# Four tensor_scalar instructions for one scalar_tensor_tensor: the marks of edge tiles in the first and the last layer of a graph network

## The chip, the cores and the metric

The kernel runs on one core of a Trainium2 chip. The metric is the device time of one execution in microseconds (us), as a median over runs. TensorE (PE), VectorE (DVE), ScalarE (ACT), GpSimd (POOL) and SyncE (SP) each run their own queue of instructions and wait for one another through semaphores.

## What is computed

Four graph layers over 3125 nodes of 128 features and 100000 edges, each layer with a layer norm and a residual sum around it. The edges come sorted by destination. The parts that the change touches are the segment sums of the first layer (two steps of attention) and of the last one (relations):

```python
edge_index = jnp.stack([src, dst])
h = jnp.maximum(_layernorm(x), 0.0)
x = x + _L0_gnn_ref(h, edge_index, ...)       # first layer
...                                           # L1 (GRU over weighted means), L2 (four gated steps)
h = jnp.maximum(_layernorm(x), 0.0)
x = x + _L3_gnn_ref(h, edge_index, edge_type_16, ...)   # last layer

def _L0_gnn_ref(...):
    for _ in range(2):
        edge_feat = jnp.concatenate([h[src], h[dst]], axis=-1)
        messages = _mlp2(edge_feat, msg_W1, msg_b1, msg_W2, msg_b2)
        att = jax.nn.sigmoid(_mlp2(edge_feat, att_W1, att_b1, att_W2, att_b2))
        aggregated = jax.ops.segment_sum(messages * att, dst, num_segments=num_nodes)
        ...

def _L3_gnn_ref(...):
    xW = jnp.einsum('ni,rio->rno', x, W)
    msg = xW[edge_type, src] * deg_inv[dst][:, None]
    return jax.ops.segment_sum(msg, dst, num_segments=num_nodes) + x @ self_loop
```

## The kernel before

The sorted edges are cut into tiles of 128 edges, one edge to a partition, and four tiles make a quad; there are 202 quads. A segment sum is done on TensorE: for each tile a 128x128 matrix `mark` holds a one where edge e (partition) goes to node n (column) of the tile's window of nodes, and the matmul of `mark` with the tile's message rows adds them to the right rows of PSUM. VectorE builds `mark` by comparing `k.tile_no[:, 0:P]`, which holds the numbers 0 to 127 along each row, with the edge's place in its window, `words[:, tile, D_LOC]`, one number a partition.

The first layer runs `attention_pass` twice (a loop of the program over two steps). It is written out quad by quad, and works as a pipeline over five queues:

- SP copies the tiles' places to `locs` (L1704).
- GpSimd gathers for each quad the four tiles' rows of the source nodes into `ring` (L1716, four indirect DMAs a quad). `ring` has 7 quads; a gather waits until TensorE is done with the quad that had the place (`s_done`).
- VectorE makes for quad g, in this order: `spread` of quad g+4 (L1725, the transposed marks by which TensorE expands a window's node rows to edges), `mark` of quad g (L1736, after `s_done` of quad g-6), then, when the gather has landed and the expanded destination rows are there (`s_part`), the sum of both (L1743, four instructions) and the four attention dots (L1747).
- TensorE expands the destination rows of quad g+4 into PSUM (`expand`, L1792, LAG = 4 quads ahead), and adds quad g's messages and attention weights (L1812, L1814).
- ScalarE copies the expanded rows of quad g+4 from PSUM to `part` (`keep`, L1760), and makes of quad g the sigmoid (L1773) and the scaled messages (L1777).

So `part`, and with it VectorE's sum, is four quads ahead of the messages. TensorE waits for the first instruction of a quad's mark by `s_mark`, which the quad's mark raises once.

The last layer runs `last_pass`, whose quads go through a loop of the program with eight quads to a body (L1571): GpSimd gathers (L1597, RING = 8 quads), VectorE makes the mark of a quad when TensorE is done with the quad eight before (L1608), and TensorE waits for mark and gather and adds four tiles (L1648). There VectorE has no other work than the marks.

In both passes the mark of a quad is one `scalar_tensor_tensor` over 128x512 elements, whose two inputs are broadcasts of `tile_no` and of the four places:

```python
eng.scalar_tensor_tensor(mark[:, g % MARK, :, :], k.tile_no[:, 0:P].unsqueeze(1).to_broadcast([P, QUAD, P]), 0.0,
                         words[:, g * QUAD:(g + 1) * QUAD, D_LOC].unsqueeze(2).to_broadcast([P, QUAD, P]),
                         ALU.add, ALU.is_equal).then_inc(s_mark, 1)
```

Of the kernel before, what the change touches and what calls it, by code (L numbers as in the profile page):

```python
# [10 lines left out]
P = 128  # L11
# [6 lines left out]
QUAD = 4  # L18
# [10 lines left out]
D_LOC, D_SRC, D_T16, D_ROW = 0, 1, 2, 4  # L29
# [1521 lines left out]
def last_pass(k, own, rows, loop, out):  # L1551

    nc = k.nc
    RING = 8
    body = QUAD * RING
    bodies, rest = divmod(NQUADS, RING)
    words, where = k.by_dst, k.where
    ring = k.sb("ring", [P, RING * QUAD, D], F32, own)  # L1560
    mark = k.sb("mark", [P, RING, QUAD, P], F32, own)
    stage = k.sb("stage", [P, RING * QUAD], I32, own)
    s_full = [k.sem(f"s_full{q}") for q in range(RING)]
    s_staged, s_mark, s_done, s_go = (k.sem(x) for x in ("s_staged", "s_mark", "s_done", "s_go"))
    s_mm, s_out, s_x, s_dve = (k.sem(x) for x in ("s_mm", "s_out", "s_x", "s_dve"))
    index = lambda t0, n: words[:, bass.ds(t0, n), D_T16]
    FREE = NB

    def every(eng, quad):

        with eng.Fori(0, bodies) as i:  # L1571
            for q in range(RING):
                quad(i, q)
        for q in range(rest):
            quad(bodies, q)

    with nc.Block() as block:
        @block.scalar
        def _(eng):
            for q in range(RING):  # L1580
                eng.activation(stage[:, q * QUAD:(q + 1) * QUAD], index(q * QUAD, QUAD), ACT.Copy).then_inc(s_staged, 1)  # L1581
            with eng.Fori(0, bodies) as i:
                for q in range(RING):

                    eng.wait_ge(s_full[q], i * (16 * QUAD) + 16 * QUAD)
                    eng.activation(stage[:, q * QUAD:(q + 1) * QUAD], index(i * body + body + q * QUAD, QUAD),  # L1586
                                   ACT.Copy).then_inc(s_staged, 1)

        @block.gpsimd
        def _(eng):  # L1590
            def quad(i, q):
                eng.wait_ge(s_staged, i * RING + q + 1)  # L1592

                eng.wait_ge(s_done, i * RING + q + 1)
                eng.sem_inc(s_go, 1)  # L1595
                for t in range(q * QUAD, (q + 1) * QUAD):
                    eng.indirect_dma_start(ring[:, t, :], None, rows,  # L1597
                                           bass.IndirectOffsetOnAxis(stage[:, t:t + 1], 0)).then_inc(s_full[q], 16)
            every(eng, quad)
            for q in range(RING):  # L1600
                eng.wait_ge(s_full[q], (bodies + (q < rest)) * 16 * QUAD)

        @block.vector
        def _(eng):
            def quad(i, q):
                at = i * body + q * QUAD
                eng.wait_ge(s_done, i * RING + q + 1)
                eng.scalar_tensor_tensor(mark[:, q, :, :], k.tile_no[:, 0:P].unsqueeze(1).to_broadcast([P, QUAD, P]), 0.0,  # L1608
                                         words[:, bass.ds(at, QUAD), D_LOC].unsqueeze(2).to_broadcast([P, QUAD, P]),
                                         ALU.add, ALU.is_equal).then_inc(s_mark, 1)  # L1610

            c = Count(eng, s_dve)
            c.step(eng.tensor_scalar(k.deg[:, :], k.deg[:, :], 1.0, None, ALU.max))
            c.step(eng.reciprocal(k.deg[:, :], k.deg[:, :]))
            for b, c0, n, w0, wn in banks():
                x = k.x[:, w0:w0 + wn, :]
                eng.wait_ge(s_mm, b + 1)
                eng.tensor_tensor(x, x, k.ps[:, FREE, 0:n].rearrange("p (w d) -> p w d", d=D), ALU.add).then_inc(s_x, 1)  # L1618
            every(eng, quad)

            eng.wait_ge(s_done, RING + NQUADS)
            eng.wait_ge(s_x, NB)
            for b, c0, n, w0, wn in banks():
                for j in range(wn):
                    x = k.x[:, w0 + j, :]
                    last = eng.scalar_tensor_tensor(x, k.ps[:, b, j * P:(j + 1) * P], k.deg[:, w0 + j:w0 + j + 1], x,  # L1626
                                                    ALU.mult, ALU.add)
                last.then_inc(s_x, 1)

        @block.tensor  # L1630
        def _(eng):
            eng.sem_inc(s_done, RING)
            open_banks(k, eng)
            for b, c0, n, w0, wn in banks():
                if b:
                    eng.wait_ge(s_x, b)
                for j in range(wn):
                    last = eng.matmul(k.ps[:, FREE, j * P:(j + 1) * P], k.hT[:, c0 + j * P:c0 + (j + 1) * P], loop[:, :],  # L1638
                                      start=True, stop=True)
                last.then_inc(s_mm, 1)  # L1640
            tiles = Where(k, eng, where)

            def quad(i, q):
                cols, _ = tiles.load(i * RING + q)
                eng.wait_ge(s_mark, i * RING + q + 1)
                eng.wait_ge(s_full[q], i * (16 * QUAD) + 16 * QUAD)
                for j in range(QUAD):
                    last = eng.matmul(k.psf[:, bass.ds(cols[j], P)], mark[:, q, j, :], ring[:, q * QUAD + j, :], start=False,  # L1648
                                      stop=False, skip_group_check=True)
                last.then_inc(s_done, 1)  # L1650
            every(eng, quad)

        @block.sync
        def _(eng):
            for b, c0, n, w0, wn in banks():
                eng.wait_ge(s_x, NB + b + 1)
                if w0 + wn < NW:
                    eng.dma_start(out[c0:c0 + n, :].rearrange("(w p) d -> p w d", p=P), k.x[:, w0:w0 + wn, :]).then_inc(s_out, 16)
                else:
                    eng.dma_start(out[c0:N, :], k.x[0:TAIL, w0, :]).then_inc(s_out, 16)  # L1660
            eng.wait_ge(s_out, 16 * NB)
    k.end_phase()
# [8 lines left out]
def attention_pass(k, own, rows, here, w_att, b_att):  # L1671
# [4 lines left out]
    RING, PARTS, SPREAD, MARK, LOCS, LAG = 7, 5, 6, 6, 4, 4  # L1676
# [3 lines left out]
    mark = k.sb("mark", [P, MARK, QUAD, P], F32, own)  # L1680
# [8 lines left out]
    s_staged, s_mark, s_done, s_go = (k.sem(x) for x in ("s_staged", "s_mark", "s_done", "s_go"))  # L1689
# [3 lines left out]
    words = k.by_dst  # L1693
# [4 lines left out]
    with nc.Block() as block:  # L1698
# [20 lines left out]
        @block.vector  # L1719
        def _(eng):  # L1720
            def spread_quad(g):
                eng.wait_ge(s_locs[g % LOCS], 16 * (g // LOCS + 1))
                if g >= SPREAD:
                    eng.wait_ge(s_exp, 2 * (g - SPREAD + 1))
                eng.tensor_scalar(spread[:, g % SPREAD, :], locs[:, g % LOCS, :], k.lane[:, 0:1], None, ALU.is_equal)\  # L1725
                   .then_inc(s_spread, 1)

            eng.memset(att[:, :, 1], 1.0).then_inc(s_set, 1)
            for g in range(LAG):
                spread_quad(g)  # L1730
            for g in range(NQUADS):
                if g + LAG < NQUADS:
                    spread_quad(g + LAG)
                if g >= MARK:
                    eng.wait_ge(s_done, g - MARK + 1)
                eng.scalar_tensor_tensor(mark[:, g % MARK, :, :], k.tile_no[:, 0:P].unsqueeze(1).to_broadcast([P, QUAD, P]), 0.0,  # L1736
                                         words[:, g * QUAD:(g + 1) * QUAD, D_LOC].unsqueeze(2).to_broadcast([P, QUAD, P]),
                                         ALU.add, ALU.is_equal).then_inc(s_mark, 1)
                eng.wait_ge(s_full[g % RING], landed(g))
                eng.wait_ge(s_part, 2 * g + 2)  # L1740
                for j in range(QUAD):
                    row = ring[:, g % RING * QUAD + j, :]
                    last = eng.scalar_tensor_tensor(row, row, 1.0, part[:, g % PARTS, j, :], ALU.mult, ALU.add)  # L1743
                last.then_inc(s_add, 1)
                eng.wait_ge(s_add, g + 1)
                for t in range(g % RING * QUAD, (g % RING + 1) * QUAD):
                    eng.scalar_tensor_tensor(ring[:, t, D:W2], ring[:, t, D:W2], 0.0, w_att[:, :], ALU.max, ALU.mult,  # L1747
                                             accum_out=dot[:, t:t + 1]).then_inc(s_dot, 1)
# [534 lines left out]
```

## Time and profile before

| what | value |
|---|---|
| median of 3 runs | 7367.22 us (7360.61 to 7370.43) |
| the profiled execution's own time | 7360.71 us |
| its span, first to last instruction | 7359.0 us |
| mean granted TensorE clock | 0.834 of 2.4 GHz |

The span is what the views of the profile divide; some 2 us of the execution lie around it. Windows of time are given in us from the span's start. A group of instructions is read as: line, engine, operation, what it writes <- what it reads, shapes, count, then busy time and mean length of one, then the idle time of the engine just before them and what ended it. "issue" stands for waits of which the profile shows no end, "remote" for waits on a semaphore that was raised by nothing the profile shows just then.

### The profile page before, as it was taken

To read this page: it belongs to the slowest core of one execution; us is meant where nothing else is said; L and a number is where in the kernel's file an instruction comes from. 1 tells how busy PE (TensorE), PEld (TensorE's weight loads), DVE (VectorE), ACT (ScalarE), POOL (GpSimd) and SP (SyncE) were. 2 spreads that over 40 slices of the span, in tenths; PEclk is the share of its full clock that TensorE was granted. 3 is DMA by queue.
4 is the path that set the end of the run, shared out by engine and by line. 5 is a ranking of instruction groups with operands and counts; after the bars stand their busy time and mean duration, and the time that the engine had idled before them with its cause. 6 is when DMAs were issued, how large, how long until landed. Compare 5 with 4: busy or idle time off the path is not lost. (4 is left out here: it accounts for less than half of the span.)

```text
span 7359.0 us, 90128 instructions
## 1 busy us (share of the span) xinstructions
PE 5271.6 (72%) x29013; PEld 3606.0 (49%) x29017; DVE 3072.4 (42%) x8102; ACT 2024.5 (28%) x4993; POOL 2446.9 (33%) x2457
## 2 busy tenths in 40 slices
PE   3557757777677777677779899999999996333333
PEld 2345536666666566666654344444444443222332
DVE  6889955555554455555556321212112123111111
ACT  2039944444444344444420200101001012000000
POOL 0000016666664566666600000000000002666666
PEclk7669978888888788888889899999999998555555
DMA  1039963333332333333348255453554524111112
GB/s 55 1 124 328 328 191 104 105 107 103 106 105 68 112 105 104 104 104 105 102 159 296 90 194 190 140 196 134 195 194 135 194 101 160 46 46 46 46 45 50
DMA packets 413679, 941.12 MB, mean 128 GB/s; under 512 B 61345, under 2 KB 270422, under 8 KB 403158
## 3 DMA queue, kind: packets, MB, share of 16 engines
q1 hardware_dynamic: 309846, 670.81, 27.3%
q0 software_dynamic: 103424, 264.92, 12.8%
q8 instruction: 249, 4.08, 0.2%
q14 instruction: 160, 1.31, 0.1%
HBM read 730.94 MB, written 204.56 MB: 127 GB/s over the span
## 5 line engine op out<-in xcount | busy, mean ns | idle before, releaser
L1716 POOL DMA_INDIRECT ring<-rows,stage x1616 | 1661.5, 1028 | 1549.7 <-issue 880.6
L1597 POOL DMA_INDIRECT ring<-rows,stage x808 | 775.3, 960 | 2865.2 <-ACT stage L1581 2484.9
L1792 PE MATMUL ps<-here,spread 128*128 x3232 | 1114.4, 476 | 721.4 <-issue 366.3
L1303 PE MATMUL ps<-strip,trans_part 128*128 128x512 f16 (+1 forms) x8232 | 1606.9, 356 | 23.7 <-DVE trans_part L1228 23.7
L1303 PEld LDWEIGHTS ps<-strip,trans_part 128*128 128x128 bf16 x8232 | 756.6, 98 | 928.7 <-issue 78.0
L1792 PEld LDWEIGHTS ps<-here,spread 128*128 128x128 f32 x3232 | 664.6, 228 | 852.5 <-issue 761.7
L1743 DVE SCALAR_TENSOR_TENSOR ring<-ring,dst_part 128x256 f32<-128x256 f32 x1616 | 579.7, 421 | 1167.8 <-ACT dst_part L1760 706.1
L1648 PE MATMUL ps<-ring,mark 128*128 128x128 f32 x1616 | 417.3, 411 | 702.5 <-issue 471.5
L1760 ACT ACTIVATE dst_part<-ps 128x512 f32<-128x512 f32 x808 | 482.5, 597 | 1448.4 <-remote 665.2
L1812 PE MATMUL ps<-ring,mark 128*128 128x128 f32 x3232 | 777.0, 331 | 1.5 <-ACT ring L1777 1.4
L1648 PEld LDWEIGHTS ps<-ring,mark 128*128 128x128 f32 x1616 | 337.1, 293 | 782.8 <-issue 782.2
L1812 PEld LDWEIGHTS ps<-ring,mark 128*128 128x128 f32 x3232 | 651.2, 224 | 69.7 <-issue 3.0
L1814 PEld LDWEIGHTS ps<-att,mark 128*128 128x128 f32 x3232 | 575.7, 223 | 0.0
L1220 DVE TENSOR_TENSOR trans<-ps,be 128x512 f32<-128x512 f32 x96 | 66.4, 691 | 1186.4 <-PE ps L1293 1186.4
L1777 ACT ACTIVATE ring<-ring,att 128x128 f32<-128x128 f32 x1616 | 554.5, 392 | 13.1
L1608 DVE SCALAR_TENSOR_TENSOR mark<-tile_no,by_dst 128x512 f32<-128x512 f32 x202 | 134.2, 698 | 961.9 <-remote 728.8
L1814 PE MATMUL ps<-att,mark 128*128 128x2 f32 x3232 | 505.0, 226 | 0.0
L1261 ACT ACTIVATE trans_part<-trans 128x512 bf16<-128x512 f32 x100 | 62.9, 629 | 1429.1 <-DVE trans L1220 1366.9
L1747 DVE SCALAR_TENSOR_TENSOR ring<-ring,w_att 128x128 f32<-128x128 f32 x1616 | 377.1, 288 | 13.8
L1586 ACT ACTIVATE stage<-by_dst 128x4 int32 x200 | 41.6, 208 | 1106.3 <-DMA ring<-rows,stage 1077.4
L872 ACT ACTIVATE piece<-ps 128x1024 f16<-128x1024 f32 x375 | 303.1, 889 | 24.2 <-PE ps L836 24.2
L2118 PE MATMUL ps<-sheet,h 128*128 128x512 f32 (+1 forms) x700 | 271.1, 550 | 9.1 <-DMA sheet<-ahead 9.1
(316 smaller groups left out, 5042.8 us busy)
## 6 DMA issues: line engine op xcount, KB each, us to landing
strip<-adj SPq DMA_DIRECT2D x392, 800.0 KB, 4.3
adj<-piece SPq DMA_DIRECT2D x120, 640.0 KB, 4.0
locs<-loc_rows SPq DMA_DIRECT2D x404, 128.0 KB
ahead<-ahead_piece SPq DMA_DIRECT2D x125, 320.0 KB, 4.2
back<-back_piece SPq DMA_DIRECT2D x125, 320.0 KB, 4.5
sheet<-ahead SPq DMA_DIRECT2D x25, 1600.0 KB, 8.5
sheet<-back SPq DMA_DIRECT2D x25, 1600.0 KB, 7.7
ring<-rows,stage POOLq DMA_INDIRECT x2424
```

What stands on the lines that cost most here:

```text
L872: eng.activation(piece[:, g % PIECES, :, unit[0] * P:(unit[0] + size) * P].rearrange("p t (e c) -> p t e c", c=HN), psf[:, n % 2 * 2 * BAN ...
L1303: last = eng.matmul(k.ps[:, b, 0:cols], part[:, (step * NW + w) % TABLES, m, t * D:(t + 1) * D], strip[:, at % RING, c0:c0 + cols], start= ...
L1597: eng.indirect_dma_start(ring[:, t, :], None, rows, bass.IndirectOffsetOnAxis(stage[:, t:t + 1], 0)).then_inc(s_full[q], 16)
L1648: last = eng.matmul(k.psf[:, bass.ds(cols[j], P)], mark[:, q, j, :], ring[:, q * QUAD + j, :], start=False, stop=False, skip_group_check=True)
L1716: eng.indirect_dma_start(ring[:, t, :], None, rows, bass.IndirectOffsetOnAxis(stage[:, t:t + 1], 0)).then_inc(s_full[g % RING], 16)
L1743: last = eng.scalar_tensor_tensor(row, row, 1.0, part[:, g % PARTS, j, :], ALU.mult, ALU.add)
L1747: eng.scalar_tensor_tensor(ring[:, t, D:W2], ring[:, t, D:W2], 0.0, w_att[:, :], ALU.max, ALU.mult, accum_out=dot[:, t:t + 1]).then_inc(s_ ...
L1760: eng.activation(part[:, g % PARTS, 2 * pair:2 * pair + 2, :], hid, ACT.Copy).then_inc(s_part, 1)
L1777: eng.activation(ring[:, t, 0:D], ring[:, t, 0:D], ACT.Relu, scale=att[:, t, 0:1]).then_inc(s_msg, 1)
L1792: last = eng.matmul(hid[:, j, :], spread[:, g % SPREAD, t * P:(t + 1) * P], here[:, bass.ds(cols[t] * 2, W2)], start=True, stop=True)
L1812: eng.matmul(k.psf[:, bass.ds(now[j], D)], mark[:, g % MARK, j, :], ring[:, t, 0:D], start=False, stop=False, skip_group_check=True)
L1814: done = eng.matmul(k.psf[:, bass.ds(scalar[j], 2)], mark[:, g % MARK, j, :], att[:, t, :], start=False, stop=False, skip_group_check=True)
```

## The change

Each quad's mark is made by four `tensor_scalar` instructions, one a tile of 128x128, that compare `tile_no` with the tile's place as a scalar of each partition. The last one of the four raises `s_mark`, so that the number of semaphore updates and their values stay. The waits ahead of the mark stay too.

```diff
             def quad(i, q):
                 at = i * body + q * QUAD
                 eng.wait_ge(s_done, i * RING + q + 1)
-                eng.scalar_tensor_tensor(mark[:, q, :, :], k.tile_no[:, 0:P].unsqueeze(1).to_broadcast([P, QUAD, P]), 0.0,
-                                         words[:, bass.ds(at, QUAD), D_LOC].unsqueeze(2).to_broadcast([P, QUAD, P]),
-                                         ALU.add, ALU.is_equal).then_inc(s_mark, 1)
+                for j in range(QUAD):
+                    last = eng.tensor_scalar(mark[:, q, j, :], k.tile_no[:, 0:P], words[:, bass.ds(at + j, 1), D_LOC], None,
+                                             ALU.is_equal)
+                last.then_inc(s_mark, 1)
...
                 if g >= MARK:
                     eng.wait_ge(s_done, g - MARK + 1)
-                eng.scalar_tensor_tensor(mark[:, g % MARK, :, :], k.tile_no[:, 0:P].unsqueeze(1).to_broadcast([P, QUAD, P]), 0.0,
-                                         words[:, g * QUAD:(g + 1) * QUAD, D_LOC].unsqueeze(2).to_broadcast([P, QUAD, P]),
-                                         ALU.add, ALU.is_equal).then_inc(s_mark, 1)
+                for j in range(QUAD):
+                    last = eng.tensor_scalar(mark[:, g % MARK, j, :], k.tile_no[:, 0:P],
+                                             words[:, g * QUAD + j:g * QUAD + j + 1, D_LOC], None, ALU.is_equal)
+                last.then_inc(s_mark, 1)
```

On VectorE, in a quad of the first layer's `attention_pass` (a row is an instruction, or as many as its x says; in brackets the semaphores that it waits for), before:

```order
L1725 TENSOR_SCALAR spread<-locs,lane 128x512 [waits s_exp,s_locs2]
L1736 SCALAR_TENSOR_TENSOR mark<-tile_no,by_dst 128x512 [waits s_done]
L1743 SCALAR_TENSOR_TENSOR ring<-ring,dst_part 128x256 [waits s_part,s_full6]
L1743 SCALAR_TENSOR_TENSOR ring<-ring,dst_part 128x256 x3
L1747 SCALAR_TENSOR_TENSOR ring,dot<-ring,w_att 128x128 [waits s_add]
L1747 SCALAR_TENSOR_TENSOR ring,dot<-ring,w_att 128x128 x3
```

And the same quad in the changed kernel, whose lines lie one or two further down:

```order
L1726 TENSOR_SCALAR spread<-locs,lane 128x512 [waits s_exp,s_locs2]
L1738 TENSOR_SCALAR mark<-tile_no,by_dst 128x128 [waits s_done]
L1738 TENSOR_SCALAR mark<-tile_no,by_dst 128x128 x3
L1745 SCALAR_TENSOR_TENSOR ring<-ring,dst_part 128x256 [waits s_part,s_full6]
L1745 SCALAR_TENSOR_TENSOR ring<-ring,dst_part 128x256 x3
L1749 SCALAR_TENSOR_TENSOR ring,dot<-ring,w_att 128x128 [waits s_add]
L1749 SCALAR_TENSOR_TENSOR ring,dot<-ring,w_att 128x128 x3
```

Between the spread and the sum there stand four instructions where there was one; nothing has changed its place or its semaphores.

On VectorE, at the start of the loop body of the last layer's `last_pass`, before (ISA and REGISTER_ALU are instructions on registers, which the engine's sequencer does):

```order
L1571 UNCONDITIONAL_BRANCH
L1571 ISA
L1608 ISA [waits s_done]
L1608 SCALAR_TENSOR_TENSOR mark<-tile_no,by_dst 128x512
L1607 REGISTER_ALU
```

And in the changed kernel:

```order
L1571 ISA
L1609 ISA [waits s_done]
L1609 TENSOR_SCALAR mark<-tile_no,by_dst 128x128
L1609 ISA
L1609 TENSOR_SCALAR mark<-tile_no,by_dst 128x128
L1609 ISA
L1609 TENSOR_SCALAR mark<-tile_no,by_dst 128x128
L1609 ISA
L1609 TENSOR_SCALAR mark<-tile_no,by_dst 128x128
L1607 REGISTER_ALU
```

A quad now has four register instructions and four comparisons in place of one of each, since each tile's place is addressed by a register. The queues of the other engines have the same instructions in the same order as before.

## Rows read from the trace of the kernel before

**Rows 1.** The page's first part: span, busy time and instructions of each engine.

```profile
span 7359.0 us, 90128 instructions
PE 5271.6 (72%) x29013; PEld 3606.0 (49%) x29017; DVE 3072.4 (42%) x8102; ACT 2024.5 (28%) x4993; POOL 2446.9 (33%) x2457
```

**Rows 2.** Stages: length, busy PE, PEld, DVE, ACT, POOL, clock, DMA, GB/s.

```profile
1060.00:2340.00 1280.00, 917.59 (x4791) 816.46 (x4790) 686.55 (x2819) 550.84 (x1598) 832.75 (x808) 0.84 0.37 104
2423.00:3710.00 1287.00, 926.56 (x4819) 826.91 (x4818) 686.61 (x2828) 555.42 (x1610) 828.33 (x808) 0.84 0.37 104
6181.00:7343.00 1162.00, 425.41 (x1647) 342.45 (x1646) 138.59 (x209) 41.58 (x200) 775.29 (x808) 0.55 0.18 46
```

**Rows 3.** Groups of the attention pass on VectorE and ScalarE, whole span.

```profile
L1743 DVE SCALAR_TENSOR_TENSOR ring<-ring,dst_part 128x256 f32<-128x256 f32 x1616 | 579.7, 421 | 1167.8 <-ACT dst_part L1760 706.1 <-issue 458.1 <-DMA ring<-rows,stage 3.6
L1760 ACT ACTIVATE dst_part<-ps 128x512 f32<-128x512 f32 x808 | 482.5, 597 | 1448.4 <-remote 665.2 <-PE ps L1792 645.6 <-issue 137.6
L1736 DVE SCALAR_TENSOR_TENSOR mark<-tile_no,by_dst 128x512 f32<-128x512 f32 x404 | 274.5, 679 | 0.9 <-issue 0.9
L1725 DVE TENSOR_SCALAR spread<-locs,lane 128x512 f32<-128x512 bf16 x404 | 204.2, 506 | 9.6 <-DMA locs<-loc_rows 9.2 <-issue 0.4
```

**Rows 4.** Waits in the first step, 1070 to 2360: total us, times, longest.

```profile
ACT dst_part L1760 <- remote: 335.9, 88, 8.6
ACT dst_part L1760 <- PE ps L1792: 323.2, 267, 2.6
PE ps L1792 <- ACT dst_part L1760: 171.8, 73, 5.8
```

**Rows 5.** The attention pass's mark alone: min/median/max ns, who waited for it.

```profile
L1736 DVE SCALAR_TENSOR_TENSOR mark<-tile_no,by_dst x404: 671/682/726, 1066.7 to 3701.9; 128x512 f32<-128x512 f32 x135
...
who waited for it (us, times):
busy tenths in 40 slices 0000001111110011111100000000000000000000
```

**Rows 6.** VectorE in a quick quad: start, length, instruction, idle before it.

```profile
1502.69 0.67 DVE L1736 SCALAR_TENSOR_TENSOR mark<-tile_no,by_dst 128x512 f32<-128x512 f32 x1
1503.81 1.46 DVE L1743 SCALAR_TENSOR_TENSOR ring<-ring,dst_part 128x256 f32<-128x256 f32 x4 [0.45 <-ACT dst_part L1760]
```

**Rows 7.** VectorE's other tensor_scalar instructions over 128x128.

```profile
98.43 2.84 DVE L1431 TENSOR_SCALAR h<-h,stat 128x128 f32<-128x128 f32 x14
L1431 DVE TENSOR_SCALAR h<-h,stat x100: 277/279/291, 98.4 to 6084.1; 128x128 f32<-128x128 f32 x100
L1882 DVE TENSOR_SCALAR mean_wide<-ones,mean x1: 286/286/286, 1027.2 to 1027.2; 128x128 f32<-128x128 f32 x1
```

**Rows 8.** The last layer's mark: group, waits, five in a row, register instructions.

```profile
L1608 DVE SCALAR_TENSOR_TENSOR mark<-tile_no,by_dst 128x512 f32<-128x512 f32 x202 | 134.2, 698 | 961.9 <-remote 728.8 <-issue 128.9 <-PE ps L1648 103.9
PE ps L1648 <- DVE mark L1608: 5.6, 4, 4.0
6536.82 3.19 DVE L1608 SCALAR_TENSOR_TENSOR mark<-tile_no,by_dst 128x512 f32<-128x512 f32 x5 [9.87 <-remote]
L1608 DVEq FUSED_REGOPS  x200: 69/69/76, 6227.8 to 7295.1; - x100
```

**Rows 9.** GpSimd's gathers of both passes, and who waited for the first layer's.

```profile
L1716 POOL DMA_INDIRECT ring<-rows,stage x1616 | 1661.5, 1028 | 1549.7 <-issue 880.6 <-ACT stage L1753 668.8 <-PE ps L1814 0.3
L1716 POOL DMA_INDIRECT ring<-rows,stage x1616: 940/952/1466, 1060.7 to 3695.2; - x180
  DVE ring L1743: 11.8, 6
L1597 POOL DMA_INDIRECT ring<-rows,stage x808: 938/944/3753, 6181.0 to 7335.8; - x162
L1597 POOL DMA_INDIRECT ring<-rows,stage x808 | 775.3, 960 | 2865.2 <-ACT stage L1581 2484.9 <-issue 378.9 <-PE ps L1648 0.9
```

**Rows 10.** GpSimd's gather that starts while the mark of rows 6 runs.

```profile
1502.82 1.36 POOL L1716 DMA_INDIRECT ring<-rows,stage  x1 [0.30 <-issue]
```

## The prediction

> **What bounds the kernel now.** I read the page's first part, then the stages, then who waits for whom in the two stages that the change touches. No engine is busy all of the span; TensorE has 72%, VectorE 42% [rows 1]. So what counts is the limit of each stage. The two attention steps take 1280 and 1287 us, the last pass 1162 us [rows 2], together 3729 of 7359 us; the rest of the program has none of the changed instructions.
>
> In an attention step a quad takes 1280 / 202 = 6.34 us, of which VectorE is busy 686.55 / 202 = 3.40 us. The reader should see in [rows 3] that VectorE's idle time, 1167.8 us, lies nearly all ahead of L1743, the sum that needs the copied expansion, and that its largest named end is ScalarE's copy L1760 (706.1 us). Of the rest, 458.1 us have no end that the profile shows; the gather is named for 3.6 us. ScalarE's copy in turn waits for TensorE's expansion: 323.2 us in one step named so, and 335.9 us under "remote", which is the same semaphore raised later than the expansion's recorded end; and TensorE waits 171.8 us for the copy [rows 4]. So the first layer runs at the pace of a ring between TensorE and ScalarE, with TensorE's signals often late. VectorE follows it: when the copy ends it sums, dots, spreads, marks, and waits again. The mark is at the tail of that run, ahead of an idle time of 1167.8 / 404 = 2.89 us a quad, and in both steps no engine is listed as having waited for it [rows 5].
>
> In the last pass a quad takes 1162 / 202 = 5.75 us. GpSimd needs four gathers of 0.94 us with 0.30 us between them [rows 9, 10], 4.96 us, so it sets the pace for most of the stage; the rest is time in which it waits too. VectorE is busy 138.59 us of the 1162 and idle 961.9 us ahead of the marks, and TensorE waited for a mark 5.6 us in four places [rows 8].
>
> **The change, part by part.** *Removed:* 404 + 202 marks of 679 and 698 ns [rows 3, 8].
>
> *Added in the first layer:* four tensor_scalar over 128x128 with a scalar of each partition. The trace has the same form in L1431: 279 ns each, and 14 in a row take 2.84 us, so one starts (2.84 - 0.28) / 13 = 0.197 us after another; a single one with one operation, L1882, takes 286 ns [rows 7]. Four in a row take 3 x 0.197 + 0.28 = 0.87 us, against 0.68 us: +0.19 us a quad, +77 us of VectorE's time over 404 quads. Bounds: if nothing overlaps, 4 x 0.286 = 1.14 us, +0.46 us a quad; if the four cost no more than one tensor_scalar over 512 elements, the spread's 0.51 us, -0.17 us a quad [rows 3, 7]. I take 0.87 us, from the row with the same form in a row. All of it lies in the idle 2.89 us ahead of L1743. The cover is not even: in a quick quad only 0.45 us are left between mark and sum [rows 6], which is still more than 0.19 us and equals the upper bound. If a sum came late by that much, the next things late would be the dots, but ScalarE needs those four quads later, some 4 x 6.34 = 25 us, so a late sum costs nothing by itself. On the path: 0 us. If the cover were gone: +77 us.
>
> *Added in the last pass:* the same four, each behind a register instruction of 69 ns [rows 8]. Five old marks in a row took 3.19 us, 0.64 us each. A new mark takes between 0.87 us and 4 x (0.286 + 0.069) = 1.42 us; I take 1.1 us, in the middle, as no row has the pair. That is +0.5 us a quad, 93 us over 202, of a quad's 5.75 us of which VectorE uses 0.69. Marks are made as soon as the quad eight before is done, while the gather for the same place has only then begun and takes 5 us, so the gather ends the wait. On the path: 0; at most, if the 5.6 us for which TensorE waited doubled, +6 us.
>
> *What VectorE's instructions do to GpSimd:* the gather that began 0.13 us after a mark took 1.36 us against a median of 0.95 [rows 9, 10]. In the last pass, where the mark is VectorE's only work, the mean gather is 960 ns against a median of 944: 808 x 16 ns = 13 us in all [rows 9]. In the first layer the mean is 1028 ns; 1616 x (1028 - 944) = 136 us come from all of VectorE's work together. Four instructions of 0.2 us should hold a gather for the rest of one of them, not for 0.41 us. In the last pass I take half of the 13 us back, -6 us (bounds: 13 us gained, 48 us lost, below). In the first layer VectorE waited for gathers 11.8 us, 6 times [rows 9], so a shorter gather gains at most that; I take 0.
>
> The Trainium skill's "SBUF — State Buffer" (section "SBUF: two separate sides") speaks against the change: GpSimd's only port pair is the second pair of VectorE; an instruction with two SBUF inputs shuts out only a GpSimd operation that reads, while a single-input one in a two-port mode shuts it out altogether, also from writing descriptors. The old mark is of the first kind, and the gather of 1.36 us agrees with it. The new mark would be of the second. By that page gathers would be held more often than now. No row here shows a chain of such instructions beside gathers.
>
> The sum: 7360.7 us, the profiled execution's own time (span 7359.0 us and some 2 around it), + 0 + 0 - 6 = 7355. The median of the runs is 6.5 us above that execution, so I forecast 7361 us, no change that can be told: 0.2% of this kernel, 15 us, is about what a measurement can tell from none.
>
> **The rivals.** *VectorE is on the path of the first layer:* +77 us, 7444 us. For it: 0.45 us of slack in a quick quad [rows 6]. Against: 2.89 us of idle time in the mean and an empty list of who waited [rows 3, 5]. It decides only if the quads' mean came near VectorE's 3.40 us plus its waits.
>
> *The whole chain of four holds GpSimd (slower):* place, the gathers of the last pass, where GpSimd sets the pace. If the chain of 0.87 us holds a gather that begins in it until its end, one gather in every 1.25 us gives a chance of 0.87 / 1.25 = 0.7 and a mean wait of 0.43 us, 0.30 us a quad, 61 us over 202, against 13 us now: +48 us, 7415 us. It decides from the point where GpSimd's 4.96 us plus the wait exceed what TensorE leaves it. For it: GpSimd is the pacemaker there and its gathers were held by marks. Against: the sums L1743 are four in a row too, and the gathers' median in the first layer is only 8 ns above that of the last pass [rows 9]. The page above makes this case, with the two-port lock as its reason.
>
> *GpSimd paces the first layer and gets faster:* half of the 136 us as the marks' share, and 13 us in the last pass, -81 us, 7286 us. For it: GpSimd is busy 832.75 of 1280 us and its gaps are 0.30 us each. Against: only 11.8 us of VectorE's waits end at a gather, and GpSimd itself waits, 880.6 us, of which 1616 x 0.30 = 485 us are those gaps [rows 9].
>
> *The change shifts the late signals of TensorE:* these took 335.9 us in one step [rows 4], and nothing in the profile says what sets them. A tenth of both steps' would be some 65 us to either side; I take 30 us, 7337 or 7397 us.
>
> **How the numbers follow.** No change: 0.60. VectorE on the path: 0.05. GpSimd held: 0.12. GpSimd faster: 0.07. Late signals moved: 0.08 faster, 0.08 slower. So faster by over 0.2%: 0.15; within: 0.60; slower: 0.25. The predicted time is that of the first case. Its own range is 7350 to 7376 us. The range for 8 in 10 reaches to the shifted signals below and to the held gathers above, 7335 to 7415 us, and leaves out the two rare cases.
>
> **What would show it.** Right: the marks of the first layer at about 0.28 us each, VectorE's busy time up by 77 + 93 us at most; L1743's (now L1745's) idle time down by about as much as the marks grew, still ended by ScalarE's copy; the attention steps 1280 to 1290 us; no engine waiting for the marks; gathers of the last pass at a mean of about 0.95 us. Wrong: TensorE waiting for L1738 or L1609; gathers with a mean over 1.0 us in the last pass, or that stage longer than 1180 us; or steps shorter by tens of us with gathers' mean near 0.95 us in the first layer.

## The result, and the profile after

The changed kernel takes 7419.97 us (8 runs, 7414.80 to 7431.02) against 7365.41 us for the kernel before beside it (8 runs): a ratio of 1.0076, 95% interval 1.0065 to 1.0087, 55 us slower. The forecast was 7361 us, no change; the range ended at 7415 us.

The page's first part, then the three stages (columns as in [rows 2]):

```profile
span 7415.0 us, 92546 instructions
PE 5283.4 (71%) x29013; PEld 3607.3 (49%) x29017; DVE 3187.5 (43%) x9920; ACT 2023.6 (27%) x4993; POOL 2378.9 (32%) x2457
```

```profile
1060.00:2365.00 1305.00, 927.78 (x4775) 825.21 (x4774) 722.60 (x3417) 548.51 (x1588) 799.60 (x808) 0.82 0.37 102
2448.00:3763.00 1315.00, 926.72 (x4818) 825.72 (x4819) 727.68 (x3435) 555.27 (x1614) 800.48 (x808) 0.82 0.37 102
6232.00:7400.00 1168.00, 430.21 (x1664) 338.18 (x1662) 174.83 (x815) 41.58 (x200) 768.65 (x808) 0.57 0.18 45
```

Against [rows 2] the attention steps are 25 and 28 us longer and the last pass 6 us; their granted clock fell from 0.84 to 0.82. The groups that answer to [rows 3, 8, 9]:

```profile
L1745 DVE SCALAR_TENSOR_TENSOR ring<-ring,dst_part 128x256 f32<-128x256 f32 x1616 | 579.4, 421 | 1117.4 <-ACT dst_part L1762 796.7 <-issue 318.8 <-DMA ring<-rows,stage 1.8
L1762 ACT ACTIVATE dst_part<-ps 128x512 f32<-128x512 f32 x808 | 482.7, 597 | 1503.0 <-remote 709.6 <-PE ps L1794 572.5 <-issue 221.0
L1738 DVE TENSOR_SCALAR mark<-tile_no,by_dst 128x128 f32<-128x128 f32 x1616 | 357.3, 285 | 8.3 <-issue 8.1
L1717 POOL DMA_INDIRECT ring<-rows,stage x1616 | 1600.1, 990 | 1667.0 <-issue 977.8 <-ACT stage L1755 666.4 <-PE ps L1816 22.7
L1609 DVE TENSOR_SCALAR mark<-tile_no,by_dst 128x128 f32<-128x128 f32 x808 | 170.4, 297 | 943.6 <-remote 711.5 <-issue 117.7 <-PE ps L1649 113.5
L1597 POOL DMA_INDIRECT ring<-rows,stage x808 | 768.7, 951 | 2876.9 <-ACT stage L1581 2480.1 <-issue 395.6 <-PE ps L1649 0.6
```

VectorE still has 1117 us of idle time ahead of its sums (1167.8 before), and no engine is listed as having waited for L1738:

```profile
L1738 DVE TENSOR_SCALAR mark<-tile_no,by_dst x1616: 267/278/423, 1066.9 to 3756.7; 128x128 f32<-128x128 f32 x180
its engine sat idle before it (us, times) until:
  issue: 8.1, 10
who waited for it (us, times):
busy tenths in 40 slices 0000001111111111111100000000000000000000
```

The gathers became shorter in both passes. What grew is ScalarE's idle time ahead of the copy of the expansion: 1448.4 to 1503.0 us. Within it the part named for TensorE fell (645.6 to 572.5 us), and "remote" (665.2 to 709.6 us) and "issue" (137.6 to 221.0 us) grew. The waits of the first step, beside [rows 4]; the last line is from the kernel before, to compare with the one above it:

```profile
ACT dst_part L1762 <- remote: 355.2, 83, 6.9
ACT dst_part L1762 <- PE ps L1794: 279.9, 246, 2.6
PE ps L1794 <- ACT dst_part L1762: 190.6, 73, 5.9
ACT dst_part L1762 <- issue: 108.6, 73, 9.9
ACT dst_part L1760 <- issue: 56.5, 47, 3.5
```

One such wait in the timeline, TensorE, ScalarE and VectorE (start, length, instruction, count, idle before it), and the clock around it (columns as in [rows 2]):

```profile
1859.96 1.12 PE L1794 MATMUL ps<-here,spread 128*128 x4
1860.08 0.86 DVE L1738 TENSOR_SCALAR mark<-tile_no,by_dst 128x128 f32<-128x128 f32 x4
1861.59 0.28 PE L1816 MATMUL ps<-att,mark 128*128 128x2 f32 x2
1866.92 0.60 ACT L1762 ACTIVATE dst_part<-ps 128x512 f32<-128x512 f32 x1 [6.53 <-remote]
1867.62 1.43 DVE L1745 SCALAR_TENSOR_TENSOR ring<-ring,dst_part 128x256 f32<-128x256 f32 x4 [6.68 <-ACT dst_part L1762]
1867.72 1.64 PE L1794 MATMUL ps<-here,spread 128*128 x3 [5.85 <-ACT dst_part L1762]
```

```profile
1850.00:1861.00 11.00, 8.61 (x53) 7.78 (x54) 8.65 (x43) 5.86 (x18) 7.33 (x8) 1.00 0.38 110
1867.00:1873.00 6.00, 5.28 (x17) 4.56 (x17) 3.57 (x17) 2.67 (x8) 4.04 (x4) 0.50 0.28 80
```

The expansion's record ends at 1861.08, but the copy that needs only its signal starts at 1866.92, 5.8 us late. From 1861.9 on all three engines stand idle; the four marks were done at 1860.94. After the wait the granted clock is 0.50, TensorE's lower level (1.2 GHz): three records take 1.64 us where four took 1.12. I call a copy late by its start less the recorded end of its expansion, where ScalarE was idle. The profile's ends of matmuls are modelled, so a late signal may also stand for an expansion that itself ran late. Of 808 copies 42 were late by over 4 us before, 201 us together, and 57 after the change, 279 us together. Late by over 0.3 us were fewer (265 before, 235 after), in all 635 and 661 us: half of the 53 us by which the two steps grew.

### The profile page after: what moved, and what is told of

It is laid out like the page before. It is cut to its first block and busy times, and to the rows that moved or that the text cites. A ratio compares the mean times of both kernels' runs of the same rounds, so it can differ in the third digit from the quotient of the medians.

```text
span 7415.0 us, 92546 instructions
## 1 busy us (share of the span) xinstructions
PE 5283.4 (71%) x29013; PEld 3607.3 (49%) x29017; DVE 3187.5 (43%) x9920; ACT 2023.6 (27%) x4993; POOL 2378.9 (32%) x2457
## 5 line engine op out<-in xcount | busy, mean ns | idle before, releaser
L1717 POOL DMA_INDIRECT ring<-rows,stage x1616 | 1600.1, 990 | 1667.0 <-issue 977.8
L1597 POOL DMA_INDIRECT ring<-rows,stage x808 | 768.7, 951 | 2876.9 <-ACT stage L1581 2480.1
L1745 DVE SCALAR_TENSOR_TENSOR ring<-ring,dst_part 128x256 f32<-128x256 f32 x1616 | 579.4, 421 | 1117.4 <-ACT dst_part L1762 796.7
L1762 ACT ACTIVATE dst_part<-ps 128x512 f32<-128x512 f32 x808 | 482.7, 597 | 1503.0 <-remote 709.6
L1609 DVE TENSOR_SCALAR mark<-tile_no,by_dst 128x128 f32<-128x128 f32 x808 | 170.4, 297 | 943.6 <-remote 711.5
L1738 DVE TENSOR_SCALAR mark<-tile_no,by_dst 128x128 f32<-128x128 f32 x1616 | 357.3, 285 | 8.3 <-issue 8.1
```

The lines of the kernel that those rows point to most:

```text
L1597: eng.indirect_dma_start(ring[:, t, :], None, rows, bass.IndirectOffsetOnAxis(stage[:, t:t + 1], 0)).then_inc(s_full[q], 16)
L1717: eng.indirect_dma_start(ring[:, t, :], None, rows, bass.IndirectOffsetOnAxis(stage[:, t:t + 1], 0)).then_inc(s_full[g % RING], 16)
L1738: last = eng.tensor_scalar(mark[:, g % MARK, j, :], k.tile_no[:, 0:P], words[:, g * QUAD + j:g * QUAD + j + 1, D_LOC], None, ALU.is_equal)
L1762: eng.activation(part[:, g % PARTS, 2 * pair:2 * pair + 2, :], hid, ACT.Copy).then_inc(s_part, 1)
```

## The experiments

"us" is the median less that of the kernel before among the same runs, "gather" the mean of one in the attention pass, "late" the copies late by over 4 us, "clock" that of the two steps. e1 to e4 ran beside one set of runs of the kernel before, and so did e5 to e8, e9 to e12, e13 to e16, and e17 with e18. Lines moved, so a group has another number in each kernel.

| run | us | ratio, 95% interval | gather ns | late | clock |
|---|---|---|---|---|---|
| changed kernel | +55 | 1.0076 (1.0065 to 1.0087) | 990 | 57 | 0.82, 0.82 |
| e1 attention part alone | +26 | 1.0035 (1.0021 to 1.0049) | 987 | 57 | 0.82, 0.84 |
| e2 four of the old kind | +29 | 1.0034 (1.0022 to 1.0046) | 987 | 58 | 0.83, 0.83 |
| e3 three small more | +4 | 1.0005 (0.9996 to 1.0014) | 1023 | 33 | 0.84, 0.85 |
| e4 one more | -2 | 0.9997 (0.9988 to 1.0006) | 1024 | 28 | 0.85, 0.85 |
| e5 changed again | +59 | 1.0077 (1.0064 to 1.0090) | 990 | 63 | 0.82, 0.84 |
| e6 changed, and a long one | +49 | 1.0063 (1.0051 to 1.0075) | 1084 | 46 | 0.80, 0.80 |
| e7 changed, more increments | +104 | 1.0140 (1.0125 to 1.0154) | 980 | 65 | 0.81, 0.82 |
| e8 before, more increments | +62 | 1.0078 (1.0065 to 1.0091) | 1015 | 70 | 0.82, 0.83 |
| e9 before, zeros | +50 | 1.0053 (1.0034 to 1.0071) | 1031 | 50 | 0.88, 0.89 |
| e10 changed, zeros | +110 | 1.0148 (1.0131 to 1.0164) | 989 | 93 | 0.87, 0.88 |
| e11 before, twice the zeros | +130 | 1.0175 (1.0158 to 1.0192) | 1023 | 48 | 0.92, 0.92 |
| e12 last pass alone | +6 | 1.0009 (0.9999 to 1.0018) | 1024 | 46 | 0.83, 0.85 |
| e13 before, no wait for TensorE | +64 | 1.0086 (1.0068 to 1.0104) | 996 | 24 | 0.81, 0.83 |
| e14 changed, no wait for TensorE | +158 | 1.0216 (1.0199 to 1.0233) | 979 | 67 | 0.80, 0.78 |
| e15 long, four behind it | +9 | 1.0013 (1.0003 to 1.0022) | 1034 | 40 | 0.84, 0.84 |
| e16 attention part again | +29 | 1.0051 (1.0030 to 1.0071) | 986 | 63 | 0.83, 0.84 |
| e17 four, long behind them | +35 | 1.0047 (1.0030 to 1.0064) | 1073 | 53 | 0.82, 0.81 |
| e18 changed, third | +30 | 1.0036 (1.0024 to 1.0049) | 987 | 68 | 0.84, 0.84 |

**Which part, and is it time, number or kind?** e1 is the attention pass's half of the diff. In e2 its mark is

```diff
+for j in range(QUAD):
+    t = g * QUAD + j
+    last = eng.scalar_tensor_tensor(mark[:, g % MARK, j, :], k.tile_no[:, 0:P], 0.0,
+                                    words[:, t:t + 1, D_LOC].to_broadcast([P, P]), ALU.add, ALU.is_equal)
```

and e3 and e4 add work behind the old mark:

```diff
+for j in range(3):                                                        # e3
+    eng.tensor_scalar(pad[:, j:j + 1], k.lane[:, 0:1], k.lane[:, 0:1], None, ALU.is_equal)
+eng.scalar_tensor_tensor(pad[:, :], k.tile_no[:, 0:P], 0.0,               # e4
+                         k.lane[:, 0:1].to_broadcast([P, P]), ALU.add, ALU.is_equal)
```

> The new marks in the attention pass alone; the last pass keeps its old mark. In the changed kernel the two attention steps were 25 and 28 us longer and the last pass about 6 us. All theories that put the loss into the attention steps expect 7408 to 7420 us here (+43 to +54 us against before). If the loss came from the last pass or from chance between two programs, 7360 to 7375 us. Three theories on the cause are kept apart by the next kernels. A, time: VectorE is busy 0.2 us longer a quad, and that delays the ring of TensorE and ScalarE although no wait is listed. B, number: three more instructions a quad. C, kind: a tensor_scalar of one SBUF input, whatever its number and time, takes something from TensorE or ScalarE that a scalar_tensor_tensor leaves.

> The attention pass's mark as four scalar_tensor_tensor over 128x128, of the old kind but in the new number. About 0.25 us from one to the next, so 0.9 to 1.1 us a mark, 0.25 to 0.4 us a quad more than before. A (time) expects at least the loss of the changed kernel, +50 to +110 us. B (number) expects the same loss as the changed kernel's attention steps, +45 to +55 us. C (kind) expects 7360 to 7375 us, no loss.

> The old mark, and behind it three tensor_scalar over 128x1 into a scratch tile that nobody reads: three more instructions a quad as in the change, each some 0.06 to 0.1 us, so 0.1 to 0.2 us a quad. B (number) expects +45 to +55 us. A (time) expects half of that to all of it, +25 to +55 us. C (kind, and the data that it moves) expects no loss, 7360 to 7375 us.

> The old mark, and behind it one scalar_tensor_tensor over 128x128 into a scratch tile: some 0.2 to 0.29 us a quad more, as much as the change adds or more, by one instruction. A (time) expects +50 to +75 us. B (number) expects a third of the changed kernel's loss, +15 to +18 us. C (kind) expects no loss, 7360 to 7375 us.

Number fell: e3 has the change's three more a quad and lost nothing that can be told. So did time: e4 adds one instruction of 282 ns a quad, more than the 0.18 us that the change adds. And kind: e2 loses as e1. What e1 and e2 share is that the long mark is gone and the gathers are shorter.

**Do shorter gathers cost?** e6 puts a long dead instruction behind the four marks, e7 and e8 one line ahead of each gather:

```diff
+eng.scalar_tensor_tensor(pad[:, :, :], k.tile_no[:, 0:P].unsqueeze(1).to_broadcast([P, QUAD, P]), 0.0,   # e6
+                         words[:, g * QUAD:(g + 1) * QUAD, D_LOC].unsqueeze(2).to_broadcast([P, QUAD, P]),
+                         ALU.add, ALU.is_equal)
+eng.sem_inc(s_go, 1)                                                                                     # e7, e8
```

> The changed kernel itself, so that it stands beside the next three on one chip. The attention pass's part measured alone was +26 us on another chip, where the kernel before took 7321 us and not 7365. With the last pass's part on top all theories expect +25 to +60 us here, a ratio of 1.0035 to 1.008.

> The changed kernel, and in the attention pass, behind the four marks, one scalar_tensor_tensor over 128x512 of the old mark's form and length, into a scratch tile of bytes that nobody reads: 0.68 us a quad more of VectorE. In the runs so far the kernels that lost 26 to 29 us were those whose gathers became shorter (mean 987 ns against 1023 to 1028), and the two that kept the long mark lost nothing, although they too added 0.28 to 0.45 us of VectorE a quad. Theory G, the gathers' pace: the old mark held a gather now and then, and without it GpSimd runs ahead and TensorE's ring pays. G expects a gather mean of 1015 ns or more here and the attention steps back at the length of before, so 25 us or more below the changed kernel of this call, in spite of VectorE's 275 us more. Theory N, the four instructions by themselves (they write the mark in four pieces, or take VectorE 0.2 us longer): the loss stays or grows, 0 to +60 us on the changed kernel.

> The changed kernel, and in the attention pass one more increment of a semaphore that nobody waits for ahead of each gather on GpSimd, some 0.03 to 0.1 us each, 0.1 to 0.4 us a quad. VectorE as in the changed kernel. G (a faster GpSimd costs) expects 15 to 50 us below the changed kernel. N expects no gain, 0 to +20 us on the changed kernel.

> The kernel before with the same increments ahead of the gathers. G, if slower gathers help in general, expects a gain, 5 to 30 us below the kernel before; G, if the old mark's hold already gave all there is, expects the same time within 10 us. N expects no gain, 0 to +20 us.

My theory G fell. In e6 the gathers are longer than before and the loss stays (10 us less than e5). The increments did not do what I meant: the gathers were no longer (980 and 1015 ns), yet both kernels lost 44 and 62 us more. So the steps react to GpSimd's queue too, and in no simple direction.

**Is it the clock?** e9 to e11 add matmuls of zeros ahead of TensorE's wait in `expand`; e12 is the last pass's half of the diff.

```diff
+for _ in range(2):                                                        # 4 in e11
+    eng.matmul(k.ps[:, 0, :], k.none[:, 0:P], k.none[:, :], start=False, stop=False, skip_group_check=True)
```

> The kernel before, and in the attention pass two matmuls of zeros over 128x512 (bf16, added to an accumulator bank, which they leave as it is) ahead of TensorE's wait for each pair's copy: four a quad, some 0.85 us of TensorE at its upper level of 2.4 GHz. Theory K, the clock: late signals and the loss of the change are one thing, TensorE at its lower level of 1.2 GHz. The ring runs a few quick quads (4.5 us, 3.9 at best) in which TensorE waits for ScalarE, then the granted clock is 0.5 for a while and quads take 7 to 10 us; the marks' timing only shifts how the two alternate. K expects that TensorE, kept at work where it waited, stays at 2.4 GHz for most of the steps: granted clock 0.95 or more there, steps below 1150 us instead of 1275, in all 7100 us or less, and the late copies nearly gone. Theory P, a port or memory that VectorE's and GpSimd's instructions share with TensorE: the extra matmuls only add to the ring, +100 us or more (404 times 0.43 to 0.85 us at the least).

> The changed kernel with the same four matmuls of zeros a quad. K expects the time of the kernel before with them, within 20 us, since with the clock held up nothing is left for the marks to shift: the attention steps then differ by less than 10 us in all, against 50 to 55. P expects the changed kernel's loss to stay, +40 to +60 us on the kernel before with the matmuls.

> The kernel before with four matmuls of zeros ahead of each pair's wait, eight a quad, 1.7 us of TensorE at 2.4 GHz. TensorE's own work is some 3.1 us a quad there, so 4.8 us with them, below GpSimd's 5.25 us. K expects steps of about 202 times 5.3 to 5.6 us, 1070 to 1130 us, if the clock stays up, and about the same as with two; P expects twice the loss of the kernel with two.

> The new marks in the last pass alone, on the kernel before. The stage of the last pass took 1150 to 1167 us in all runs so far, with the old mark in one of the long ones too, so the new mark there is worth little: 0 to +10 us on the kernel before. If the two parts of the change add up, this is +25 us, the difference between the whole change (+55 to +60) and the attention pass's part measured alone on another chip (+26).

K fell. The two steps of e9:

```profile
1060.00:2378.00 1318.00, 1017.54 (x5501) 836.27 (x5602) 684.34 (x2821) 551.54 (x1602) 831.10 (x808) 0.88 0.36 102
2471.00:3770.00 1299.00, 1000.29 (x5491) 828.18 (x5589) 684.40 (x2817) 550.81 (x1595) 831.18 (x805) 0.89 0.37 102
```

The clock rose from 0.84 to 0.88 and the steps still grew by about 38 and 12 us. Copies late by over 0.3 us did not become fewer (265 before, 294 here), and the changed kernel lost its 60 us on top (e10 less e9). In e11 the clock came to 0.92, still with 240 such copies, and the loss came to 130 us; the 0.95 that K counted on was not reached. So a higher clock did not remove the late signals, and in the timeline the clock is lower behind one, not ahead of it. e12 has the last pass's part: +6 us, hardly told from none.

**GpSimd's wait, and the order on VectorE.** In e13 and e14 ScalarE writes a quad's list only when TensorE is done with the place, and GpSimd drops its own wait and increment:

```diff
-if g >= RING:
-    eng.wait_ge(s_done, g - RING + 1)
-eng.sem_inc(s_go, 1)
...
-if g + RING < NQUADS:                           # ScalarE, ahead of the sigmoid
-    eng.wait_ge(s_full[g % RING], landed(g))
-    fetch_list(g + RING)
...
+if j == 1 and g and g - 1 + RING < NQUADS:      # ScalarE, behind its first copy
+    eng.wait_ge(s_full[(g - 1) % RING], landed(g - 1))
+    eng.wait_ge(s_done, g)
+    fetch_list(g - 1 + RING)
```

e15 has, behind the old mark that stays in use, four dead short ones; e17 has the same four ahead of it:

```diff
+for j in range(QUAD):
+    eng.tensor_scalar(pad[:, j, :], k.tile_no[:, 0:P], words[:, g * QUAD + j:g * QUAD + j + 1, D_LOC], None,
+                      ALU.is_equal)
```

> The kernel before, but in the attention pass GpSimd no longer waits for TensorE: ScalarE, which writes the list of a quad's rows into the staging tile, does so after its first copy of the quad, when TensorE has finished the quad whose place is to be filled, and GpSimd waits for the list alone; its increment of the semaphore that nobody waits for is gone too. Late signals of TensorE end some 1.0 to 1.6 us after the end of a gather in most cases, while GpSimd waits for TensorE; and more semaphore work on GpSimd brought more of them (65 and 70 late by over 4 us, against 42 before). Theory H, the signals hang on that wait: late copies fall from 265 to below 100 in number, the steps from 1275 to 1150 us or less, 7100 us in all or less. Theory K alone (clock and ring, GpSimd's wait has no part): about the time of before, 7340 to 7400 us, as the gathers start within 1 us of where they did.

> The changed kernel with the same edit. H expects the time of the one before with the edit, within 15 us: without late signals nothing is left that the marks could move. K alone expects the changed kernel's loss to stay, +40 to +60 us.

> The kernel before with its long mark in use, and behind it four tensor_scalar over 128x128 into a scratch tile of bytes that nobody reads: the run that had the four in use and the long one dead, with the roles exchanged. Both keep VectorE 0.8 to 0.9 us a quad longer than before. If VectorE's time is what costs once it is long enough, this loses as that run did, +40 to +60 us. If the mark in four pieces is what costs, this stays within 10 us of before.

> The new marks in the attention pass alone, once more, to stand beside the others on this chip. On a chip where the kernel before takes 7360 us and more I expect +45 to +55 us, what the whole change loses less the last pass's 6; if the loss is +26 us as on the faster chip, the two parts of the change do not add up.

> The kernel before with its long mark in use, and ahead of it, between the spread and the mark, the four tensor_scalar over 128x128 into the scratch tile of bytes: the same instructions as in the run that had them behind the mark, which lost 9 us. Theory O, the order: the long instruction must come right behind the spread, as it holds a gather there; O expects the loss of the changed kernel, +30 to +60 us. Theory Q, the pieces: only the mark in use, written in four pieces, loses; Q expects -5 to +20 us.

> The changed kernel once more. Where the kernel before takes 7365 us in this call, 7420 us as twice already, a ratio of 1.0076. Where it takes 7321 us, either +57 us again, so that the two parts of the change (+26 to +29 us and +6 us by themselves) do not add up, or +30 to +35 us, so that the loss itself depends on whatever makes the kernel before 45 us faster in some calls.

H fell: without GpSimd's wait the late copies stay (286 by over 0.3 us, though only 24 by over 4 us) and both kernels are slower; the change then costs 95 us (e14 less e13). The edit also gives ScalarE, which is in the ring, a wait for TensorE and puts its list behind a copy, so the 64 us of e13 are not the price of GpSimd's wait alone.

e15 and e17 are the pair that tells most, though they ran on two chips and not side by side; the kernel before took 7322 us beside e15 and 7324 us beside e17. The steps (two rows) and the gathers of e15, then of e17:

```profile
1060.00:2326.00 1266.00, 910.35 (x4795) 812.06 (x4795) 848.16 (x3629) 552.03 (x1602) 834.81 (x808) 0.84 0.38 106
2412.00:3682.00 1270.00, 911.38 (x4785) 815.34 (x4784) 848.49 (x3625) 551.29 (x1595) 833.61 (x805) 0.84 0.38 105
L1717 POOL DMA_INDIRECT ring<-rows,stage x1616 | 1671.4, 1034 | 1511.5 <-issue 834.8 <-ACT stage L1757 666.9 <-PE ps L1818 9.8
```

```profile
1060.00:2346.00 1286.00, 921.29 (x4797) 820.96 (x4795) 841.28 (x3628) 551.66 (x1599) 859.60 (x808) 0.82 0.37 104
2432.00:3718.00 1286.00, 919.66 (x4790) 822.13 (x4791) 839.63 (x3630) 551.51 (x1597) 871.16 (x805) 0.81 0.37 103
L1717 POOL DMA_INDIRECT ring<-rows,stage x1616 | 1734.0, 1073 | 1485.9 <-issue 806.1 <-ACT stage L1757 668.4 <-PE ps L1818 11.3
```

The instructions are the same, and so is VectorE's busy time within 1% (848 and 840 us a step). Only the order differs, and e17 loses 26 us more against the kernel before (1.0047 and 1.0013, intervals apart): its steps are 20 and 16 us longer, the clock 0.82 and 0.81 instead of 0.84. So 0.8 us more of VectorE a quad costs 9 us behind the long mark, and the order costs 26. Theory Q (the mark in pieces) fell, as e17's mark is in one. That the order alone can cost is shown by this pair. The runs that change VectorE's queue alone fit theory O: those with the long instruction right behind the spread (e3, e4, e12, e15) lost 9 us at most; those that moved it or took it away (e1, e2, e6, e16, e17, the changed kernel) lost 26 us or more. That all of these lost for one reason is not shown: gathers became longer in e6 and e17 and shorter in e1 and e2. In e17 GpSimd is busy 25 and 38 us more a step than in e15, which may be its reason, though VectorE waited only 5.9 us for gathers there; the changed kernel has nothing of that kind.

One more thing divides these runs as the order does: in all that moved the long instruction or took it away, the mark is done later, by some 0.2 to 0.9 us a quad. TensorE's queue has its wait for the mark ahead of an expansion. But in the changed kernel a quad's mark was done at least 16.8 us before that expansion started, and in e17 at least 15.0 us, so a late mark is not the reason.

e18 settles another doubt. The kernel before took 7321 to 7324 us in three sets of runs and 7363 to 7367 us in the other three; one chip gave both, 7321 and 7363 us. Beside 7324 us the change costs +30 us, as much as its attention part alone beside 7321 and 7322 us (e1, e16); beside 7363 and 7365 us, +59 and +55. The size of the loss is not a constant of the change.

None of these kernels beats the one before; e4 is level with it.

## Why the prediction was wrong, step by step

- *The ring of TensorE and ScalarE paces the attention steps and VectorE follows*: right. L1745 still idles 1117 us and its largest named end is still the copy.
- *Four marks in 0.87 us, +77 us of VectorE's time*: right. The timeline has 0.86 us, and L1738 is busy 83 us more than the mark of [rows 3].
- *On the path: 0 us* in the first layer, steps of 1280 to 1290 us: this step failed. They took 1305 and 1315 us. I took an empty list of waiters and 2.89 us of idle time for cover. The lists are still empty, and VectorE's longer time is not the price: e4 and e15 add more of it than the change and lost 9 us at most. But they do not show that the ring is indifferent to what VectorE runs when: with the same instructions, e15's order cost 9 us and e17's 35. The sum had no term for it but the rival below.
- *The last pass's mark hidden, 0 us*: held, +6 us by e12, whose interval reaches to none. TensorE waited 6.7 us for L1609 in 7 places instead of 5.6 in 4 [rows 8]. The 1.1 us that I took for a mark there was too much: VectorE's busy time grew by 36 us, not by 93.
- *Gathers of the last pass at about 0.95 us*: right, 951 ns. *-6 us from them*: the gathers took 6.6 us less in all, but the stage did not follow them and is 6 us longer.
- *GpSimd held by the whole chain*, with the two-port lock that the Trainium skill gives in "SBUF — State Buffer" (section "SBUF: two separate sides"): did not come. Beside the new marks the mean gather fell from 960 to 951 ns in the last pass and from 1028 to 990 ns in the first layer. In the first layer a gather that began during an old mark took 1265 ns in the mean, one that began during a new mark 955 ns, and one that ran beside an idle VectorE 945 ns before and 948 ns after. For the new marks the trace differs from what I drew from that section, and the measurement decides; whether they ran in a two-port mode, on which the section makes the lock depend, no view tells. *GpSimd faster, -81 us*: the gathers did get shorter, by 61 us in the first layer, and it gained nothing; VectorE waited for them 1.8 us.
- *The change shifts TensorE's late signals*: this is the rival that fits best, toward the slow side, which I gave 0.08 of the chance. Copies late by over 4 us rose from 42 to 57; that they made all of the loss is not shown. I gave it 30 us. It measured 55 and 59 us beside a kernel before of 7365 and 7363 us, and 30 us beside one of 7324. For a term of 335.9 us in one step [rows 4] whose cause I could not name, a tenth of both steps, some 65 us, was a guess; I took less than half of it without a reason, and the chance should have been far larger.

Open is what makes TensorE's signals late, and through what the order on VectorE acts on it. Neither GpSimd's wait (e13), nor the length of the gathers (e6, e17), nor the clock (e9) is it alone. Nor do loads of code coincide with it: a packet of the instruction queues began during the wait or within 1.5 us ahead of it for 20 of the 57 copies late by over 4 us (8 of 42 before), no more than chance would give. The gathers do coincide: 30 of the 57 copies (27 of 42 before) start 1.0 to 1.8 us after a gather's end, where times taken at random would do so in under a quarter of the cases. What ties the two is not shown, and in e13, without GpSimd's wait, it is 18 of 24. Late copies by over 4 us went with the loss in most kernels, but not in e13 (24 of them, +64 us), nor in e11 (48, +130 us), whose matmuls of zeros take time themselves.

## What to carry to other kernels

Where the pace comes from a ring of two engines whose signals are late for a reason that the profile does not name, "nobody waited for it" bounds only the time of an off-path instruction, not what its place does. Give such a change a wide range with more room on the slow side, and run it. Extra work on the idle engine was cheaper here behind what stood there, with the old order kept (e15 against e17).

## What was not expected of the hardware

- TensorE's signals can reach ScalarE 4 to 6 us after the recorded end of the matmul, while VectorE, ScalarE and TensorE stand idle (5.8 us at 1861); in the 6 us behind that wait the granted clock was 0.50, its lower level.
- One more increment of a semaphore that nobody waits for, ahead of each gather, 1616 in all, cost 62 us and 44 us, with gathers no longer than without (e8, e7).
- The same kernel, unchanged, took 7321 us in one set of runs and 7363 us in another on the same chip, 0.6% apart, more than many edits here.
- A gather that began during one long two-input VectorE instruction (679 ns) took 1265 ns in the mean; one that began during one of the four short ones took 955, hardly more than the 948 beside an idle VectorE.
